# A long convolution by Fourier transform and an axial attention on one core: four product tiles and split statistics, and pixel sums with the weights stationary

### Which function is being tuned?

```python
x = x + conv(_gn(x))          # x: (64, 192, 56, 56)
x = x + attn(_gn(x))

def conv(x, z, ...):
    ...                        # k: a 55 x 55 filter for each of 192 channels, from a small network of sines
    xf = jnp.fft.rfft2(x, s)
    kf = jnp.fft.rfft2(k[0], s)
    y = jnp.fft.irfft2(xf * kf[None], s)
    y = y[..., Kh // 2:Kh // 2 + H, Kw // 2:Kw // 2 + W]
    return y + bias * x

def attn(x, ...):
    row_ft = x.mean(axis=3)
    col_ft = x.mean(axis=2)
    row_attn = _axial_attn(row_ft, col_ft, x.transpose(0, 1, 3, 2), N, Wq, Wk, Wv, mem_kv, Wo, bo, gq, gk, gv)
    col_attn = _axial_attn(col_ft, row_ft, x, M, Wq, Wk, Wv, mem_kv, Wo, bo, gq, gk, gv)
    ...                        # in it: v = Wv of _rms(v_map) (each pixel over its channel norm), summed over rows or columns
    return row_part[:, :, :, None] + column_part[:, :, None, :]

def _gn(v, G=32, eps=1e-5):    # mean and variance over 6 channels of an image
    ...
```

### Which lines change?

KP goes from 112 to 120 partitions: the two halves of the images now stand at partitions 0 and 64, with cleared partitions between them, so x is loaded and stored in two pieces. B has four column tiles of 32 images by a quarter of the frequencies each (11, 11, 10, 10, padded to 11), in two passes over the halves of the images: 88 matmuls of 112 columns. ScalarE empties them with 6 activations for a channel and not 12, the transpose goes in four parts over 32-wide blocks, and D is 8 matmuls of 56 rows in two column tiles, with one set of inverse weights and no accumulation. One of the three copies of A that VectorE took goes to ScalarE. `bn_stats` works on three channels at a time and not six, spread over more steps. The squares are added up over a group's six channels on GpSimd, and VectorE reduces them once for a group. In the attention the weights (112 pixels by 112 places) are stationary and the pixels (192 channels) move; a copy on ScalarE and a matmul with a constant (`picked`) bring the sums back to channels on partitions. The order of pixels in a chunk follows from that. The diff, cut to its core:

```diff
 HALF = 64
-KP = 2 * H
+KP = HALF + H
...
+QUARTER = 32
+U_PER = [11, 11, 10, 10]
+U_FROM = [0, 11, 22, 32]
+UQ = max(U_PER)
+VD = W // 4
 
 A_UNITS = [3, 3, 3, 3, 2, 2]
-B_UNITS = [4, 4, 4, 3, 3, 3]
-DVE_A = (0, 1, 2)
...
-PE_STEP = "B0 A0 B1 D0 A1 B2 D1 A2 B3 A3 D2 B4 A4 B5 A5 D3".split()
...
-ACT_STEP = "B0 A0 Q0 B1 A1 B2 A2 B3 A3 B4 A4 B5 A5".split()
...
-DVE_STEP = "T0 A0 T1 D0 A1 N0 D1 A2 R0 N1 S0 D2 N2 D3".split()
...
+B_UNITS = [4, 4, 3]
+DVE_A = (0, 1)
+
+STAT_CH = {0: (0, range(0, 5), range(5, 10), range(10, 16)), 1: (0, range(16, 21), range(21, 26), range(26, 32)),
+           2: (1, range(0, 3), range(3, 6), range(6, 10)), 3: (1, range(10, 15), range(15, 20), range(20, 26)),
+           4: (1, range(26, 29), range(29, 32))}
+CS = CG // 2
+PE_STEP = "B0 A0 A1 B1 A2 B2 D0 A3 D1 A4 B3 D2 A5 B4 D3 B5".split()
...
+ACT_STEP = "B0 A0 A1 B1 A2 B2 A3 Q0 A4 B3 A5 B4 B5".split()
...
+DVE_STEP = "H0 H1 A0 A1 R0 D0 G0 N0 D1 N1 D2 N2 D3 G1 S0".split()
...
+                def gather(it, n):
+
+                    if not live(it, n):
+                        return
+                    first = n % CG == 0
+                    if live(it, n + 3):
+                        pool.wait_ge(toep_made, 2 * (it * CI + n + 4))
+                    pool.wait_ge(squared, it * CI + n + 1)
+                    if first:
+                        wait(pool, sq_summed, it * 2 + n // CG)
+                        nc.gpsimd.tensor_tensor(energy[:], square[:], ones[:].rearrange("p (o w) -> p o w", o=1)
+                                                .broadcast_to([KP, HB, W]), ALU.mult).then_inc(gathered, 1)
+                    else:
+                        nc.gpsimd.tensor_tensor(energy[:], energy[:], square[:], ALU.add).then_inc(gathered, 1)
...
-                            u = UH * half + sum(B_UNITS[:k]) + r
-                            mm = pe.matmul(pb[HALF * half:HALF * half + B, k % PB_BANKS, 2 * W * r:2 * W * r + 2 * W],
-                                           xhat[0:KT, par, u, :], toep[0:KT, at, u].rearrange("p v r -> p (v r)"),
+                    p, t = divmod(k, len(B_UNITS))
+                    for r in range(B_UNITS[t]):
+                        for q in range(4):
+                            u = U_FROM[q] + min(sum(B_UNITS[:t]) + r, U_PER[q] - 1)
+                            mm = pe.matmul(pb[QUARTER * q:QUARTER * q + HB, k % PB_BANKS, 2 * W * r:2 * W * r + 2 * W],
+                                           xhat[0:KT, par, u, HB * p:HB * p + HB], toep[0:KT, at, u].rearrange("p v r -> p (v r)"),
                                            start=True, stop=True)
                     mm.then_inc(b_mm, 1)
...
-                    part, vh = divmod(k, 2)
-                    pe.wait_ge(turned, (it * CI + n) * 2 + part + 1)
+                    pe.wait_ge(turned, (it * CI + n) * 4 + 3 + k // 2)
                     wait(pe, d_add, (it * CI + n) * ND + k - 1)
-                    for r in range(2):
-                        mm = pe.matmul(pd[0:KP, k % 2, 0:VP // 2 * HB], inv[:, 2 * vh + r, :],
-                                       prodT[:, VP // 2 * part:VP // 2 * part + VP // 2, vh + r, :],
-                                       start=(r == 0), stop=(r == 1))
+                    for p in range(2):
+                        mm = pe.matmul(pd[HALF * p:HALF * p + HALF, k % 2, 0:VD * HB], inv[:],
+                                       prodT[:, p, VD * k:VD * k + VD, :], start=True, stop=True)
                     mm.then_inc(d_mm, 1)
...
                         act.wait_ge(scale_out, it * 2 + n // CG + 1)
-                        wait(act, turned, (it * CI + n - 1) * 2)
+                    if t == 0:
+                        wait(act, turned, (it * CI + n - 1) * 4 + 2 * p + 2)
                     act.wait_ge(b_mm, (it * CI + n) * NBU + k + 1)
-                    size, u0 = B_UNITS[k], sum(B_UNITS[:k])
-                    for vh in range(2):
-                        src = pb[:, k % PB_BANKS, 0:2 * W * size].rearrange("p (u a v r) -> p a v r u", u=size, a=2, r=2)[:, vh]
-                        dst = prod[:, n % 2, :, 0:84].rearrange("p v (a r u) -> p a v r u", a=2, r=2)[:, vh, :, :, u0:u0 + size]
-                        ins = nc.scalar.activation(dst, src, ACT.Copy, scale=scale_of[:, s:s + 1])
-                    ins.then_inc(b_out, 1)
+                    size, i0 = B_UNITS[t], sum(B_UNITS[:t])
+                    src = pb[:, k % PB_BANKS, 0:2 * W * size].rearrange("p (u v r) -> p v r u", u=size, r=2)
+                    dst = prod[:, p, :, 0:2 * UQ].rearrange("p v (r u) -> p v r u", r=2)[:, :, :, i0:i0 + size]
+                    nc.scalar.activation(dst, src, ACT.Copy, scale=scale_of[:, s, p:p + 1]).then_inc(b_out, 1)
...
-                def bn(slot, images):
+                def bn(slot, a, images):
                     for b in images:
-                        ins = nc.vector.bn_stats(stats[:, b, :], x[0:KP, slot, :, W * b:W * b + W])
+                        ins = nc.vector.bn_stats(stats[:, a, b, :], x[0:KP, slot, CS * a:CS * a + CS, W * b:W * b + W])
                     return ins
...
-                def turn(it, n, part):
+                def turn(it, n, p, half):
                     if not live(it, n):
                         return
-                    if part == 0:
-                        dve.wait_ge(b_out, (it * CI + n + 1) * NBU)
-                    wait(dve, d_mm, (it * CI + n - 1) * ND + 2 * part + 2)
-                    rows = slice(VP // 2 * part, VP // 2 * part + VP // 2)
-                    nc.vector.transpose(prodT[:, rows].rearrange("p v k b -> p (v k b)"),
-                                        prod[:, n % 2, rows].rearrange("p v l -> p (v l)")).then_inc(turned, 1)
+                    dve.wait_ge(b_out, (it * CI + n) * NBU + len(B_UNITS) * (p + 1))
+                    wait(dve, d_mm, (it * CI + n - 1) * ND + 2 * half + 2)
+                    rows = slice(W // 2 * half, W // 2 * half + W // 2)
+                    nc.vector.transpose(prodT[:, p, rows].rearrange("p v b -> p (v b)"),
+                                        prod[:, p, rows].rearrange("p v l -> p (v l)")).then_inc(turned, 1)
...
                         return
-                    part, vh = divmod(k, 2)
                     dve.wait_ge(d_mm, (it * CI + n) * ND + k + 1)
-                    w0 = W - VP // 2 - VP * vh - VP // 2 * part
-                    rows = image(slice(0, KP), n)[:, :, w0:w0 + VP // 2]
-                    y = pd[0:KP, k % 2, 0:VP // 2 * HB].rearrange("p (i b) -> p b i", b=HB)[:, :, ::-1]
+                    w0 = W - VD - VD * k
+                    rows = image(slice(0, KP), n)[:, :, w0:w0 + VD]
+                    y = pd[0:KP, k % 2, 0:VD * HB].rearrange("p (i b) -> p b i", b=HB)[:, :, ::-1]
                     nc.vector.tensor_tensor(rows, y, rows, ALU.add).then_inc(d_add, 1)
...
                 def square_sums(it, n):
-                    if not live(it, n):
+                    if not live(it, n) or n % CG < CG - 1:
                         return
-                    dve.wait_ge(squared, it * CI + n + 1)
-                    nc.vector.reduce_sum(rs[:, n % CI, 1, :], square[:], AX.X).then_inc(sq_summed, 1)
+                    dve.wait_ge(gathered, it * CI + n + 1)
+                    nc.vector.reduce_sum(rs[:, n % CI, 1, :], energy[:], AX.X).then_inc(sq_summed, 1)
...
-                def weighted_sums(j, block):
-
-                    for h in range(2):
-                        at = SPAN * h + ROWS * (block // HB2)
-                        mm = pe.matmul(psum[0:HC, 0, at:at + TERMS],
-                                       xT[:, j % 2, block, HC * h:HC * h + HC], by_block[:, block, :],
-                                       start=(block + h == 0), stop=(block + h == BLOCKS), skip_group_check=True)
-                    if block % HB2 == HB2 - 1:
+                def weighted_sums(j, u):
+
+                    for side in range(UB):
+                        mm = pe.matmul(psum[0:PLACES, 0, C * side:C * side + C], of_block(UB * u + side), xT[:, j % 2, UB * u + side, :],
+                                       start=(u + side == 0), stop=(u + side == UNITS), skip_group_check=True)
+                    if u % (UNITS // 2) == UNITS // 2 - 1:
                         mm.then_inc(S["sums_mm"], 1)
+
+                def picked(N):
+
+                    wait(pe, "sums_copied", N + 1)
+                    wait(pe, "v_made", N)
+                    for m in range(2):
+                        for side in range(UB):
+                            mm = pe.matmul(pq[0:HC, 0, 3 * W * m:3 * W * m + 3 * W], gathered[:, side, HC * m:HC * m + HC],
+                                           pick[:, side, :], start=(side == 0), stop=(side == 1))
+                    mm.then_inc(S["picked"], 1)
...
                             turned_block(n, j, lap + AHEAD)
                         if weigh:
...
                                 pe.wait_ge(S["plain"], 2)
```

(119 more changed lines are left out.)

229 lines of the change are left out of this document (115 added, 114 removed).

### What did one profiled run look like?

The page is one execution under the profiler, slowest core; times in us unless marked ns, Lnnn a source line. Parts: engine busy times, 40 slices in busy tenths (PEclk is TensorE's granted clock), DMA queues, the critical chain, the costliest instruction groups (busy, mean ns, idle before and its releaser), DMA issues. The chain is left out here.

```text
span 5520.1 us, 129154 instructions
## 1 busy us (share of the span) xinstructions
PE 4808.7 (87%) x46030; PEld 3639.0 (66%) x46030; DVE 4234.7 (77%) x6017; ACT 3929.8 (71%) x11570; POOL 2425.8 (44%) x2162
## 2 busy tenths in 40 slices
PE   5799899889998898988988989968888888888887
PEld 2566566566665566656656666648888887887886
DVE  3588878887788788878887888875767777677777
ACT  3677677777777777767767777747777777777774
POOL 3333333333333333333333333326666666666664
PEclk7899999999999999999999999988999999999998
DMA  4688787888787888877878788758777777777775
GB/s 133 106 154 157 140 155 148 146 149 148 148 155 141 156 150 146 151 143 150 154 140 156 148 144 149 131 116 152 181 177 176 180 177 176 180 178 179 178 178 141
DMA packets 1278143, 850.99 MB, mean 154 GB/s; under 512 B 1207839, under 2 KB 1208729, under 8 KB 1276848
## 3 DMA queue, kind: packets, MB, share of 16 engines
q1 hardware_dynamic: 1277456, 841.77, 76.1%
HBM read 517.98 MB, written 320.95 MB: 152 GB/s over the span
## 5 line engine op out<-in xcount | busy, mean ns | idle before, releaser
L588 ACT ACTIVATE c_xhat<-c_pa 64x252 f32<-64x252 f32 (+1 forms) x3456 | 1388.1, 402 | 569.0 <-PE c_pa L490 538.9
L467 POOL TENSOR_TENSOR c_toep<-c_toep,c_minus 56x2352 f32<-56x2352 f32 x192 | 790.5, 4117 | 2272.9 <-DMA c_toep<-khat 2272.9
L520 PE MATMUL c_pd<-c_prodT,c_inv 128*112 128x448 f32 x3072 | 1386.0, 575 | 127.2 <-DVE c_prodT L707 127.2
L603 ACT ACTIVATE c_prod<-c_pb,c_scale_of 128x224 f32<-128x224 f32 (+1 forms) x2304 | 891.6, 447 | 394.4 <-PE c_pb L507 379.3
L490 PE MATMUL c_pa<-c_fwd,s_x 114*64 114x168 f32 x12288 | 1121.0, 314 | 29.4 <-DMA s_x<-c_below 26.6
L507 PEld LDWEIGHTS c_pb<-c_toep,c_xhat 120*64 120x64 f32 x16128 | 856.6, 138 | 414.0 <-issue 402.1
L507 PE MATMUL c_pb<-c_toep,c_xhat 120*64 120x112 f32 x16128 | 1004.8, 263 | 141.0 <-ACT c_xhat L588 108.7
L490 PEld LDWEIGHTS c_pa<-c_fwd,s_x 114*64 114x64 f32 x12288 | 823.8, 139 | 303.4 <-issue 274.2
L1075 PE MATMUL t_psum<-t_weights,t_xT 112*96 112x140 f32 x7168 | 1014.8, 287 | 1.5 <-ACT t_vfeat L1204 0.9
L520 PEld LDWEIGHTS c_pd<-c_prodT,c_inv 128*112 128x112 f32 x3072 | 492.9, 180 | 603.9 <-issue 548.2
L1075 PEld LDWEIGHTS t_psum<-t_weights,t_xT 112*96 112x96 f32 x7168 | 879.1, 166 | 7.0 <-issue 1.3
(11 more groups left out here) (138 smaller groups left out, 4497.5 us busy)
## 6 DMA issues: line engine op xcount, KB each, us to landing
c_toep<-khat SPq DMA_DIRECT2D x192, 882.0 KB
s_x<-in_x SPq DMA_DIRECT2D x192, 784.0 KB, 6.0
x<-s_x SPq DMA_DIRECT2D x192, 784.0 KB, 11.0
t_x<-x SPq DMA_DIRECT2D x128, 672.0 KB, 5.5
out<-t_x SPq DMA_DIRECT2D x128, 672.0 KB, 5.5
t_x<-x SPq DMA_DIRECT2D x128, 504.0 KB, 4.5
out<-t_x SPq DMA_DIRECT2D x128, 504.0 KB, 5.3
c_toep<-khat SPq DMA_DIRECT2D x192, 147.0 KB
```

What stands on the lines that cost most here:

```text
L467: nc.gpsimd.tensor_tensor(lower[:, :, :, 0], upper[:, :, :, 1], minus[0:W].rearrange("p (u v) -> p u v", u=1).broadcast_to([W, U, W]), ALU ...
L520: mm = pe.matmul(pd[0:KP, k % 2, 0:VP // 2 * HB], inv[:, 2 * vh + r, :], prodT[:, VP // 2 * part:VP // 2 * part + VP // 2, vh + r, :], sta ...
L588: ins = nc.scalar.activation(dst, src, ACT.Copy)
L603: ins = nc.scalar.activation(dst, src, ACT.Copy, scale=scale_of[:, s:s + 1])
```

### What were the times without the change?

| | |
|---|---|
| time, median of 3 (lowest to highest) | 5530.67 us (5510.74 to 5538.52) |
| the profiled execution: its own time, its span | 5522.3 us, 5520.1 us |
| busy share of the span: PE, PEld, DVE, ACT, POOL | 87%, 66%, 77%, 71%, 44% |
| DMA packets, mean rate | 1278143, 154 GB/s |
| mean granted clock of TensorE | 0.958 |

### What did the forecast say?

The prediction took TensorE to bound both stages of the kernel before. From 5531 us it subtracted 345 us for the convolution and 135 us for the attention, giving 5051, so 5050 us, 8 in 10 between 4910 and 5270.

### What happened to the run time?

Run time stayed within half a per cent, down by 0.35%.

The changed kernel takes 5494.23 us (median of 20 runs, 5486.58 to 5505.99), the kernel before 5513.43 us (20 runs). The ratio is 0.9965, 95% interval 0.9955 to 0.9975: 0.35% faster, where 8% was forecast; a change within 0.5% had been given a chance of 0.03. The profiled execution has a span of 5492.2 us.

The account below looks back on a forecast made before the run.

Parts of the forecast that it names:

- a convolution faster by 345 us: Convolution: each of 192 channels 1.8 us shorter, at 16.6 us, 345 us less in all.
- an attention faster by 135 us: Attention: each of 64 images 2.1 us shorter, from about 27.3 to 25.2 us, 135 us less.
- TensorE bounds both stages: Kernel before: TensorE is the limit, busy 543 of 600 us in the convolution and 521 in the attention.
- The DMA work stays 0.81 x 18.4 = 14.9 us ... I expect a channel at 16.6 us: Convolution: DMA work unchanged; three resources between 14 and 15 us, none fully used, so a channel takes 16.6 us.
- the rest turns into waits for VectorE and for the filters' loads: Convolution: most of TensorE's gain of some 2.5 us a channel is kept; the remainder becomes these waits.
- B, the product with the filters: Convolution: with four tiles at once, about 35 ns a record, 6.2 us of TensorE a channel, against 5.2 before.
- the rival: Convolution: doubled weight loads keep B at 62 ns a record, 10.9 us a channel; kernel 5815 us; chance of slower 0.07.
- D, the inverse transform: Convolution: two column tiles side by side take about half of TensorE's 7.2 us a channel, 3.7 us.
- TensorE in all: Convolution: TensorE's work for a channel falls by some 2.5 us, from 16.7 to 14.2 us.
- VectorE at 14.6: Convolution: less reduction, about 1.1 us more transposing; VectorE's work for a channel goes from 15.3 to 14.6 us.
- The sums with the weights stationary: Attention: 56 records of 192 columns at about 190 ns, 10.6 us of TensorE an image, against 15.8 before.

Follow-up runs that it names:

- the run with small filter loads: The changed kernel, with each filter load after the first three bringing only 7 of the 42 frequencies, so products use stale filters; 5236.47 us.

### Why was the prediction wrong?

**The main cause.** The forecast was a convolution faster by 345 us and an attention faster by 135 us, 5050 us in all; measured were 5494 us. The attention gained 94 us (the new attention alone in the old kernel: 5428 us against 5523 beside it). The convolution lost about 66 us, although TensorE's and VectorE's work in it fell. Its pace was set by SyncE, the engine that issues the DMAs: in every channel it waits for the landing of the store, the last thing that it has issued, before it issues the next load of x. With the store issued ahead of the filter load, and nothing else changed, the kernel took 5281 us. The landing has next to no weight in the old kernel, where the same exchange gave 0.2%. Under it lies a second limit, the chain of small operations that makes each group's mean and scale. Without the chain the changed kernel gained only some 17 us in the original order of the queue, but with the store ahead as well it took 5066 us.

**"TensorE bounds both stages" was right for the kernel before, and did not say how far below the next limit lay.** TensorE was busy for 90% of the convolution's window, and the exchange in the queue moved the time by 0.2%. But the next limit was at hand in the profile before. One round of SyncE (start and duration, us), the page's line of the store, and a window near the end of that round (stretch in us; busy us of TensorE, its weight loads, VectorE, ScalarE, GpSimd; then clock, DMA share, GB/s):

```profile
2319.29 0.34 SPq L432 DMA_DIRECT2D rsum<-c_rs  x1
2319.88 0.35 SPq L397 DMA_DIRECT2D s_x<-in_x  x1
2320.48 4.70 SPq L405 DMA_DIRECT2D c_toep<-khat  x2
2325.47 1.73 SPq L425 DMA_DIRECT2D x<-s_x  x1
```

```profile
x<-s_x SPq DMA_DIRECT2D x192, 784.0 KB, 11.0
```

```profile
2335.00:2338.00 3.00, 3.00 (x42) 2.51 (x41) 3.00 (x3) 2.94 (x7) 3.00 (x1) 1.00 0.01 2
```

The sums and the load of x take 1.2 us of issuing (2319.29 to 2320.48), the filter load 5.0 us (to 2325.47), and the store 11.0 us from issue to landing. An estimate from these rows is some 17 us for a round, so lighter engines could hardly bring a channel of 18.4 us below that; after the change, with x loaded and stored in two pieces, a round took 18.1 us. The window shows the hole too: the DMA share is 0.01 for 3 us, while TensorE and VectorE are busy for all of it. In the kernel before the hole cost nothing.

**"The DMA work stays 0.81 x 18.4 = 14.9 us ... I expect a channel at 16.6 us": this is the step that failed.** It took the mean DMA share for work that runs beside that of TensorE and VectorE, and had no term for SyncE's round, in which nothing is in flight at the end. In the changed kernel a channel took 18.75 us at a share of 0.84: 1.04 over 12 us in the middle of one round, 0.06 and 0.00 at the ends of two. 192 x (18.75 - 16.6) is 413 us, the bulk of the 444 us that were missing. The exchange alone gave back 213 us, and the exchange and the missing chain together 429 us. Share times channel is no fixed amount of work either, though the bytes of a channel's loads and store stay the same: it was 14.9 us in the kernel before, 0.76 x 18.4 = 14.0 us there with the exchange, 0.84 x 18.75 = 15.8 us in the changed kernel, and 0.91 x 16.2 = 14.8 us with the store ahead and no chain. That the last of these kernels came near the forecast, 5066 us for 5050, is no credit to it, as it leaves out work that the kernel needs.

**"the rest turns into waits for VectorE and for the filters' loads" stopped one step short.** Over 1000:3400 TensorE did wait for VectorE, 212.6 us ahead of its products of the forward and the inverse transform, and 28.5 us for GpSimd's work on the filter. But VectorE in turn waited for the load of x (139.8 us in 20 waits), in the half of the statistics that the change still asks for early in a group, and that load waited for the landing.

**The chain and the turn of the loop had no term.** A plain step of the engines took 14.8 us in the run with small filter loads, and every sixth step 25.0 us, because ScalarE and TensorE wait in order for the statistics' chain; a sum of busy times for a mean channel has no place for it. By the runs the chain is worth up to 216 us. Once in 12 channels the loop turns, and there TensorE stood idle without any wait that the profile shows: 3.0 us in 1000:2800 before, 100.9 us after, about 1 us a channel. With the store ahead and no chain it was still 115.5 us. No run took it out, so what it costs the kernel isn't shown.

**The sizes of the engines' work held in the main.** B, the product with the filters, was put at 6.2 us of TensorE for a channel and took 753.3/127 = 5.9, 34 ns for a record; so its four column tiles do run beside each other, and the rival, that twice as many weight loads would bring B to 10.9 us and the kernel to 5815 us, is refuted. D, the inverse transform, was put at 3.7 us and took 4.1. TensorE in all was put at 14.2 us and took 1430/96 = 14.9, VectorE at 14.6 and took 1317/96 = 13.7.

**The attention was over-estimated by 40 us.** The sums with the weights stationary were put at 190 ns for a record and took 660.4/3038 = 217 ns, 12.2 us for an image and not 10.6. An image takes 25.8 us, forecast 25.2.

**The lower clock follows the idle stretches, and then has a price.** TensorE's granted clock fell from 0.98 to 0.91 in the convolution. In one gap of the changed kernel TensorE stood still from 2348.04 to 2357.32 us, and the clock was 1.00 up to 2350 and 0.50, the 1.2 GHz level, from 2351 on (stretch in us; busy us of TensorE, its weight loads, VectorE, ScalarE, GpSimd; then clock, DMA share, GB/s):

```profile
2349.00:2350.00 1.00, 0.00 (x0) 0.00 (x0) 0.00 (x0) 0.96 (x5) 1.00 (x1) 1.00 0.00 0
2351.00:2352.00 1.00, 0.00 (x0) 0.00 (x0) 0.00 (x0) 0.01 (x1) 1.00 (x2) 0.50 0.79 244
```

Over 1000:2800 the clock was 0.90 in the changed kernel, 0.93 with the exchange and 0.96 with the chain away too, and the same products kept TensorE busy for 14.9, 14.3 and 13.8 us a channel.

What stays open: whether the exchange gains by what lies behind the store or by the store's earlier landing (its median fell from 11.0 to 5.9 us in the old kernel) was not separated. Nor were, within the chain, the waits of TensorE and ScalarE for its place in VectorE's order and the blocking by GpSimd that is told below; in the step of 25.0 us that blocking took 4.2 us. And the parts of the changed convolution were not tried one by one, so it isn't shown which of them alone would have moved the old kernel.

### What carries over to other kernels?

Before you count on a lighter engine, follow the DMA-issuing queue through one period: what it waits for, what is still in flight at that moment, and how long one round of it takes. Where it waits for the landing of the last thing that it issued, as here, the DMA engines run dry and the round is a floor for the period. Issue what you will wait for first and something large behind it (here an exchange of two issues, worth 213 us with the chain and 411 us without). A mean DMA share of 0.8 says nothing of this by itself, so look at its timeline for holes. And a chain that comes once in six steps has to be costed as a step of its own.

### What did the runs show of the hardware that was not expected?

**A small operation of VectorE can wait inside for GpSimd.** The small operations at lines 695 to 720, in the chain behind `bn_stats`, mostly take 0.18 to 0.27 us, but some took nearly ten times that or more when they met GpSimd's work on the filter. In the changed kernel one at line 720, 0.18 us elsewhere, took 3.79 us and ended with GpSimd's. Timelines of the changed kernel, VectorE and GpSimd:

```profile
2272.14 0.19 DVE L718 TENSOR_TENSOR c_part<-c_pm,c_part 120x32 f32<-120x32 f32 x1
2272.37 3.79 DVE L720 TENSOR_SCALAR c_mv<-c_part 120x32 f32<-120x32 f32 x1
2276.07 1.10 DVE L757 STREAM_TRANSPOSE c_prodT<-c_prod 128x896 f32<-128x896 f32 x1
```

```profile
2272.02 4.10 POOL L485 TENSOR_TENSOR c_toep<-c_toep,c_minus 56x2352 f32<-56x2352 f32 x1 [4.83 <-DMA c_toep<-khat]
2276.07 2.30 POOL L488 COPY c_toep<-c_toep 56x2352 f32<-56x2352 f32 x1
```

In the run with small filter loads the operations of lines 695 and 696, 0.27 us each, took 2.47 and 2.31 us; they ended at 2206.17 and 2208.40 us, and GpSimd's two operations at 2206.04 and 2208.28. The operation of line 718, which reads one operand from PSUM, ran beside GpSimd's in 0.19 us; lines 695 and 696 read two from SBUF. The Trainium skill, "SBUF — State Buffer", section "SBUF: two separate sides", has VectorE and GpSimd share a port pair under an exclusive lock, taken by VectorE in a 2-port mode or with two SBUF inputs. The trace agrees for lines 695, 696 and 718. Line 720 reads one operand from SBUF, so there it would be the 2-port mode, which no row shows. In these rows the blocked time stands as busy time of VectorE's operation and not as a wait.

**The turn of the loop cost less when the filter loads were small.** Once in 12 channels TensorE, and VectorE with it, stand with "issue" as the only reason. Over 1000:2800, the kernel before, the changed kernel, and the one with small filter loads (us in total, times, longest):

```profile
DVE c_prodT L707 <- issue: 32.1, 6, 5.7
PE c_pb L507 <- issue: 3.0, 2, 1.6
```

```profile
PE c_pb L545 <- issue: 100.9, 36, 11.1
DVE c_prodT L757 <- issue: 65.5, 8, 9.5
```

```profile
DVE c_prodT L757 <- issue: 39.0, 8, 5.4
PE c_pb L545 <- issue: 32.7, 12, 6.0
```

The longest wait falls from 11.1 to 6.0 us when the filter loads shrink, with the same instructions. The Trainium skill, "Runtime: NRT & Kernel Launch", section "Instruction fetch mechanics", says that a taken branch out of the fetched window makes the engine wait for a DMA of the target's instructions. The traces fit that, as such a fetch could meet the other transfers, but no run here shows the fetch itself. In the kernel before, VectorE's longest such wait was 5.7 us at a DMA share of 0.81, so a busy DMA queue by itself is not enough for the long ones.
